# Column sums with one column of ones, y halves on VectorE, products of ones at the start, and a redrawn order

## The diff under test

Column sums: each block of 128 squared columns is now the stationary operand of a product with one column of ones, so that the sums of a block stand down the partitions. VectorE takes the largest over the 8 blocks, ScalarE puts it on a diagonal, one f32 product with ones spreads it over all partitions, and VectorE takes the largest of 128. The sums stand in `down_p` alone. For groups 0 and 1 the quotient y is multiplied on VectorE in two halves, each behind its reciprocal. TensorE first makes 18 products of ones with ones. The calls of the head, of a few places in the middle, and of the end (groups 5 to 7) are put in another order on all engines; the loop over groups 2 to 6 is as before.

```diff
+            def column_diagonal(w):
+                largest, done = ((up_largest, up_diag), (gate_largest, gate_diag))[w]
+                act.wait_ge(ident_arrived, 16)
+                act.wait_ge(largest, 1)
+                nc.scalar.activation(col_diag[:, w, :], ident[:, :], ACT.Copy, scale=col_max[:, w, 0:1])\
+                    .then_inc(done, 1)
...
+            def wkv_half(g, k):
+                dve.wait_ge(S["wkv_pool"], after("wkv_pool", "num", g))
+                dve.wait_ge(S["wkv_dve"], after("wkv_dve", f"rden{k}", g))
+                nc.vector.tensor_tensor(y_t[:, k * TW:(k + 1) * TW], num[:, k * TW:(k + 1) * TW],
+                                        rden[:, k * TW:(k + 1) * TW], ALU.mult).then_inc(y_ready, 1)
...
-            def largest_column(w):
+            def column_tops(w):
 
                 summed, done = ((up_summed, up_largest), (gate_summed, gate_largest))[w]
                 dve.wait_ge(summed, 1)
-                for c in range(2):
-                    nc.vector.reduce_max(col_max[:, w, c:c + 1], (down_p, mix_p)[c][:, :], AX.X).then_inc(done, 1)
+                nc.vector.reduce_max(col_max[:, w, 0:1], down_p[:, w * MI:(w + 1) * MI], AX.X).then_inc(done, 1)
+
+            def largest_column(w):
+                crossed, done = ((up_crossed, up_largest), (gate_crossed, gate_largest))[w]
+                dve.wait_ge(crossed, 1)
+                nc.vector.reduce_max(col_max[:, w, 1:2], down_p[:, (w + 1) * P:(w + 2) * P], AX.X).then_inc(done, 1)
                 dve.wait_ge(done, 2)
-                nc.vector.tensor_scalar(col_sq[:, w:w + 1], col_max[:, w, 0:1], col_max[:, w, 1:2], TINY,
-                                        ALU.max, ALU.max).then_inc(done, 1)
+                nc.vector.tensor_scalar(col_sq[:, w:w + 1], col_max[:, w, 1:2], TINY, None, ALU.max).then_inc(done, 1)
...
             wkv_scan_a(0)
+            column_tops(1)
             wkv_inverse(0, 1)
             wkv_inverse(0, 0)
+            wkv_half(0, 1)
             largest_column(1)
+            wkv_half(0, 0)
+            row_scales(1)
             wkv_residual(0)
+            column_tops(0)
             stats2(0)
             aggr2(0)
             var2(0)
+            prep_low(0)
+            shift2(0)
             largest_column(0)
...
+            combine(5)
             weights_factor(7)
-            masked(6, 1)
             masked(6, 0)
             attention_residual(7)
             stats4(7)
             aggr4(7)
             var4(7)
-            combine(5)
+            masked(6, 1)
             shift4(7)
...
+            def warm_up():
+
+                pe.wait_ge(setup_pool, 1)
+                for _ in range(18):
+                    nc.tensor.matmul(up_p[1][:, :], ones_b[:, :],
+                                     ones_b[:, :].unsqueeze(1).broadcast_to([P, 4, P]), start=True, stop=True)
...
-                for c in range(2):
+                for m in range(MI):
+                    c = m // (MI // 2)
                     pe.wait_ge(squares, c + 1)
                     for k in range(KH):
-                        o = nc.tensor.matmul((down_p, mix_p)[c][:, :], ones_b[:, :], squared[:, w, c, k, :],
+                        o = nc.tensor.matmul(down_p[:, w * MI + m:w * MI + m + 1],
+                                             squared[:, w, c, k, m % 4 * P:(m % 4 + 1) * P], ones_b[:, 0:1],
                                              start=k == 0, stop=k == KH - 1)
                 o.then_inc(done, 1)
+
+            def column_cross(w):
+                diagonal, done = ((up_diag, up_crossed), (gate_diag, gate_crossed))[w]
+                pe.wait_ge(diagonal, 1)
+                nc.tensor.matmul(down_p[:, (w + 1) * P:(w + 2) * P], ones_f[:, :], col_diag[:, w, :],
+                                 start=True, stop=True).then_inc(done, 1)
...
+            warm_up()
             n1_transposed(0)
             prep(0)
+            column_sums(1)
             prep(1)
-            column_sums(1)
+            prep(4)
+            column_cross(1)
             prep(2)
-            prep(3)
             y_transposed(0)
             column_sums(0)
-            prep(4)
+            prep(3)
+            column_cross(0)
+            prep(5)
             down_cross()
-            prep(5)
             n2_transposed(0)
...
             output_first(5, 0, 0)
+            output_first(5, 0, 1)
+            output_first(5, 1, 0)
             n4_transposed(6)
+            output_first(5, 1, 1)
+            output_second(5)
             logits(6)
-            ranks(6, 1)
             n3_transposed(7)
+            score_masks(7)
+            scores(7)
             choice(6)
-            score_masks(7)
-            output_first(5, 0, 1)
-            scores(7)
-            mask(6, 0)
             ranks(6, 0)
             weights_transposed(7)
             mask(6, 1)
-            output_first(5, 1, 0)
-            output_first(5, 1, 1)
+            mask(6, 0)
             readout(7)
-            output_second(5)
+            ranks(6, 1)
             output_first(6, 0, 0)
```

More of the change, by code:

```diff
@@ L48 @@
             "stats0n stats1n aggr0n aggr1n varn shiftn",
-    wkv_pool="rstd ev2 den num y rstdn",
+    wkv_pool="rstd ev2 den num rstdn",
     wkv_act="norm0 norm1 e2_0 e2_1 e1_0 e1_1 norm0n norm1n",
@@ L83 @@
     ("ffn_pe", 1): "nT gate0 up0 gate1 gate2 up1 gate3 up2 up3 down",
[1 row of a table added]
     ("ffn_act", 0): "hi tanh0 tanh1 tanh2 tanh3 tanh4 tanh5 hhi0 hhi1 hhi2 tanh6 tanh7 hhi3",
     ("ffn_act", 1): "hi tanh0 tanh1 tanh2 tanh3 hhi0 tanh4 tanh5 hhi1 tanh6 tanh7 hhi2 hhi3",
[1 row of a table removed]
[1 row of a table added]
     ("ffn_dve", 0): "lo z0 h0 z1 h1 z2 h2 z3 h3 x2",
     ("ffn_dve", 1): "lo z0 h0 z1 h1 z2 h2 z3 h3 x2",
[1 row of a table added]
     ("ffn_pool", 0): "hlo0 hlo2 hlo1 hlo3",
[3 rows of a table removed]
[3 rows of a table added]
     ("moe_dve", 5): "lo lmax diff ranked rtop onehot hm0 hm1 rsum rinv coef",
-    ("moe_dve", 6): "lo lmax diff ranked rtop onehot hm1 hm0 mlo0 mlo1 rsum rinv coef",
+    ("moe_dve", 6): "lo lmax diff ranked rtop onehot hm0 hm1 mlo0 mlo1 rsum rinv coef",
     ("moe_dve", 7): "lo lmax diff ranked rtop onehot hm0 hm1 mlo0 rsum rinv coef mlo1",
@@ L183, in flamingo_kernel @@
         col_sq = sb("col_sq", [P, 2])
+        col_diag = sb("col_diag", [P, 2, P])
         col_inv = sb("col_inv", [P, 2])
@@ L253, in flamingo_kernel @@
         rest_in = sem("rest_in")
+        y_ready = sem("y_ready")
         small_in = sem("small_in")
@@ L260, in flamingo_kernel @@
         up_summed, gate_summed = sem("up_summed"), sem("gate_summed")
+        up_diag, gate_diag = sem("up_diag"), sem("gate_diag")
+        up_crossed, gate_crossed = sem("up_crossed"), sem("gate_crossed")
         up_largest, gate_largest = sem("up_largest"), sem("gate_largest")
@@ L421, in wkv_quotient @@
                 pool.wait_ge(S["wkv_dve"], after_all("wkv_dve", ["rden0", "rden1"], g))
-                nc.gpsimd.tensor_tensor(y_t[:, :], num[:, :], rden[:, :], ALU.mult)\
-                    .then_inc(S["wkv_pool"], 1)
+                nc.gpsimd.tensor_tensor(y_t[:, :], num[:, :], rden[:, :], ALU.mult).then_inc(y_ready, 2)
             def columns(q):
@@ L511, in _ @@
             columns(0)
-            wkv_quotient(0)
+            column_root(1)
             columns(1)
             columns(2)
-            column_root(1)
             root2(0)
+            columns(3)
             column_root(0)
-            columns(3)
             butterfly(1, 0)
@@ L525, in _ @@
             wkv_weighted(1)
+            wkv_denominator(1)
             hidden_low(0, 0)
-            wkv_denominator(1)
             wkv_numerator(1)
@@ L530, in _ @@
             hidden_low(0, 1)
-            wkv_quotient(1)
             hidden_low(0, 3)
             root2(1)
+            root1(2)
             moe_norm_root()
-            root1(2)
             setup_mask()
-            setup_ident()
             root3(0)
             wkv_weighted(2)
+            setup_ident()
+            wkv_denominator(2)
             setup_expand()
-            wkv_denominator(2)
+            experts_low(0)
             hidden_low(1, 0)
-            experts_low(0)
             wkv_numerator(2)
@@ L547, in _ @@
             hidden_low(1, 2)
-            experts_low(1)
             hidden_low(1, 3)
             root4(0)
+            root2(2)
+            experts_low(1)
             experts_low(2)
-            root2(2)
             with pool.Fori(2, GROUPS - 1) as i:
@@ L569, in _ @@
             hidden_low(7, 0)
+            hidden_low(7, 1)
             mask_low(5, 1)
-            hidden_low(7, 1)
             hidden_low(7, 2)
@@ L784, in _ @@
             weight_squares(1, 1)
+            column_diagonal(1)
             down_squares(0)
-            down_squares(1)
+            row_diagonal()
             weight_squares(0, 0)
             weight_squares(0, 1)
-            row_diagonal()
+            prep_hi(0)
+            column_diagonal(0)
+            down_squares(1)
```

(150 more changed lines are left out.)

## What the kernel has to compute

```python
x = x + tanh(g_xattn[0]) * wkv(time_decay, time_first, layernorm(x), ctx)   # y = num / den, per channel over time
x = x + tanh(g_ffn[0]) * ffn(layernorm(x), SU_ug, SU_dp, Wscale_ug, Wscale_dp, W_up, W_gate, W_down)
x = x + tanh(g_xattn[1]) * attention(layernorm(x), ctx, mask)
x = x + tanh(g_ffn[1]) * experts(layernorm(x), A, Bw, Wg)

def ffn(x):                       # fwht: normalised Walsh-Hadamard transform
    x = fwht(x * SU_ug) / SCALE
    x_up = x @ W_up.T * (Wscale_ug[:INTER] * SCALE)
    x_gate = x @ W_gate.T * (Wscale_ug[INTER:] * SCALE)
    x = fwht(silu(x_gate) * x_up * SU_dp) / SCALE
    return x @ W_down.T * (Wscale_dp * SCALE)
```

## The kernel as it stood

| | |
|---|---|
| time, median of 3 runs | 261.51 us |
| the profiled execution: its time / its span | 260.05 us / 258.3 us |
| busy: PE (TensorE) | 238.3 us, 92% of the span |
| busy: DVE (VectorE) | 211.1 us, 82% |
| busy: ACT (ScalarE) | 156.2 us, 60% |
| busy: POOL (GpSimd) | 138.9 us, 54% |
| chain that ended last, by engine | PE 84%, DVE 6%, ACT 4%, DMA 3% |

### Profiler output for the unedited kernel

One profiled execution on the slowest core, in us unless ns is written; L12 is line 12 of the kernel. 1 busy time (PEld: TensorE's weight loads), 2 busy tenths in 40 slices (PEclk: granted clock), 3 DMA queues, 4 the chain that ended last, 5 costly groups with the idle time before them and its releaser, 6 DMA issues.

```text
span 258.3 us, 6170 instructions
## 1 busy us (share of the span) xinstructions
PE 238.3 (92%) x2022; PEld 198.4 (77%) x2022; DVE 211.1 (82%) x547; ACT 156.2 (60%) x347; POOL 138.9 (54%) x137
## 2 busy tenths in 40 slices
PE   0698999979999999999999999999999999998794
PEld 0344766858878988898889988998899888977573
DVE  2588899879988997899789978997899785473855
ACT  2763896369747942795269626971697264835531
POOL 5278986678962893269416942694259520651100
PEclk9999999999999999999999999999999999999999
DMA  7999500000000000100010001000100010000021
GB/s 211 418 415 411 229 3 1 3 0 1 3 0 4 0 4 0 42 0 0 0 41 0 0 0 41 0 0 0 41 0 0 0 41 3 0 3 0 10 74 41
DMA packets 3776, 13.14 MB, mean 51 GB/s; under 512 B 681, under 2 KB 1321, under 8 KB 2994
## 3 DMA queue, kind: packets, MB, share of 16 engines
q1 hardware_dynamic: 3474, 12.75, 12.7%
q10 hardware_dynamic: 288, 0.21, 0.3%
HBM read 10.87 MB, written 2.10 MB: 50 GB/s over the span
## 4 chain that ended last, share of the span: by engine, by line
PE 84%; DVE 6%; ACT 4%; DMA 3%; issue 1%; SPq 0%; POOL 0%; DVEq 0%; ACTq 0%
PE gate_p L1520 22%; PE up_p L1520 15%; PE down_p L1653 14%; PE up_p L1754 7%; PE mix_p L1705 3%; DMA raw_gate<-w_gate_t 3%; PE mix_p L1721 3%; PE tp_a L1514 3%; PE tp_b L1514 2%; PE gate_p L1569 2%; PE up_p L1569 1%; PE tp_a L1535 1%; ACT n L587 1%; DVE st L920 1%; PE mix_p L1520 1%
## 5 line engine op out<-in xcount | busy, mean ns | idle before, releaser
L587 ACT ACTIVATE n<-x_all,shift,rstd 128x256 f32 (+1 forms) x64 | 35.1, 600 | 49.3 <-DVE shift L949 36.2
L373 POOL TENSOR_TENSOR rstd<-var,neg_half 128x2 f32<-128x2 f32 x32 | 22.4, 700 | 68.5 <-DVE var L937 64.0
L490 POOL TENSOR_TENSOR h_h<-h_f,h_h 128x512 f16<-128x512 f32 x32 | 36.8, 1159 | 18.4 <-ACT h_h L726 18.3
L1653 PE MATMUL down_p<-down_h,h_h 128*128 128x256 f16 x384 | 46.6, 273 | 0.0
L1520 PE MATMUL up_p<-n2h,up_h 128*128 128x256 f16 x384 | 46.2, 273 | 0.0
L1520 PE MATMUL gate_p<-n2h,gate_h 128*128 128x256 f16 x384 | 45.7, 273 | 0.0
L1520 PEld LDWEIGHTS gate_p<-n2h,gate_h 128*128 128x128 f16 x384 | 37.4, 98 | 5.6 <-DVE n2h L1197 0.7
L1520 PEld LDWEIGHTS up_p<-n2h,up_h 128*128 128x128 f16 x384 | 37.6, 98 | 5.2 <-issue 1.1
L1653 PEld LDWEIGHTS down_p<-down_h,h_h 128*128 128x128 f16 x384 | 37.1, 98 | 5.7
L920 DVE BATCH_NORM_STATS2 st<-x_all 128x6 f32 (+1 forms) x64 | 24.0, 418 | 7.1 <-DMA x_all<-x_tok 4.2
L1037 DVE RECIPROCAL rden<-den 128x256 f32<-128x256 f32 x16 | 27.8, 1742 | 0.0
(11 more groups left out here) (209 smaller groups left out, 421.9 us busy)
## 6 DMA issues: line engine op xcount, KB each, us to landing
c_all<-ctx_tok SPq DMA_DIRECT2D x1, 2048.0 KB, 21.5
out_tok<-x_all SPq DMA_DIRECT2D x7, 256.0 KB, 2.0
x_all<-x_tok SPq DMA_DIRECT2D x1, 1536.0 KB, 15.7
v_all<-ctx_chan SPq DMA_DIRECT2D x1, 1536.0 KB, 18.8
raw_gate<-w_gate_t SPq DMA_DIRECT2D x1, 1024.0 KB, 7.3
raw_up<-w_up_t SPq DMA_DIRECT2D x1, 1024.0 KB, 9.3
raw_down<-w_down_t SPq DMA_DIRECT2D x1, 1024.0 KB, 11.4
x_all<-x_tok SPq DMA_DIRECT2D x2, 256.0 KB, 7.1
```

Source lines behind the costliest of these rows:

```text
L373: nc.gpsimd.tensor_tensor(dst, src, exponent, ALU.pow).then_inc(done, 1)
L490: nc.gpsimd.tensor_tensor(h_h[1][:, 2 * p:2 * p + 2, :], h_f[:, p % 2, :].rearrange("p (m t) -> p m t", m=2), h_h[0][:, 2 * p:2 * p + 2, : ...
L587: nc.scalar.activation(dst[:, b, :], xg(g, b), ACT.Identity, bias=shift[k][:, b:b + 1], scale=rstd[k][:, b:b + 1])\
L1653: o = nc.tensor.matmul(down_p[:, b * D:(b + 1) * D], h_h[a][:, m, b * T:(b + 1) * T], down_h[w][:, m, :], start=a == w == m == 0, stop=(a, ...
```

## On the chip

The edit hardly moved the run time (-0.47%).

The new kernel takes 259.57 us (median of 22 runs, 257.56 to 261.35) against 260.99 us before (22 runs, 259.64 to 263.05): a ratio of 0.9953, with a 95% interval of 0.9933 to 0.9973, so 1.4 us less by the medians. The 22 times of the new kernel are not one cloud. They stand in three groups, and the mean granted clock of TensorE in each run tells them apart.

| mean granted clock | runs of the new kernel | median us | runs of the kernel before (42, beside the experiments) | median us |
|---|---|---|---|---|
| 1.000 | 5 | 257.73 | 21 | 260.22 |
| 0.992 to 0.993 | 10 | 259.53 | 20 | 261.47 |
| 0.986 to 0.987 | 7 | 260.93 | 1 | 262.61 |

The account below looks back on a forecast made before the run. TensorE was taken to set the pace in head and middle loop, the last group's chain of normalisation, attention and second normalisation in the tail. 261.5 - 0.6 (head) - 0.9 (tail) = 260.0 us, between 258.2 and 261.4.

Parts of the forecast that it names:

- The products of ones save 2.1 us of slow start, of which most is spent again: Head, first transform: eighteen products before the weights land take away about 2.1 us of slow start; most is spent again.
- The sixteen loads and the cross products cost 1.8 us more: Head, column sums: 1.4 us instead of 0.86, twice, plus two cross products of about 0.35 us: 1.8 us more on TensorE.
- TensorE's wait behind the two maxima: Head: the maxima over 512 columns (1.21 us on the chain) become short, and TensorE's wait of about 1 us goes.
- The halves of y only replace GpSimd's product: Head: multiplying y in halves on VectorE only replaces GpSimd's product; no gain of its own was counted.
- The head gains 1.3 us, of which only 0.6 arrive because VectorE is nearly full: Head: 2.1 + 1.0 - 1.8 = 1.3 us, 0.6 kept, as VectorE is nearly full from 20 to 49 us.
- The tail gains 0.9 us: Tail: rank products (1.33 us) and combining group 5 (0.89 us) leave the way; of 2.2 us, 0.9 kept.

## Review

### Why the prediction was right about the time and wrong about where it comes from

Forecast were 260.0 us (258.2 to 261.4), faster with a chance of 0.67; measured were 259.57 against 260.99 before, a ratio of 0.9953 (0.9933 to 0.9973), so faster. The main cause of the outcome is the head, which became some 2.4 us shorter by the medians (2.0 to 2.25 us in three traces, at the last group's FFN residual) by three parts, less what falls of TensorE's clock took back. At full clock the time went from 260.22 to 257.73 us. On the kernel before, the products of ones alone brought 0.65 us; the new column sums on top of them 0.7 us; the rest of the change, that is the halves of y and the orders, 1.15 us. Of that rest the halves are about 1.0 us, since the new kernel with y back on GpSimd took 258.88 us against 257.90 (both with seven more products of ones in TensorE's idle time in the tail). The new tail order is 0.1 us at most. Each part is uncertain by about 0.2 us (the kernel before took 260.25 us at full clock in one set of runs and 260.08 in another), and holds for the order in which the parts were put in; the new order of the head by itself was not tested.

- **The products of ones save 2.1 us of slow start, of which most is spent again: right, for other reasons.** They run at half speed first (loads 0.43 us apart), and the first four passes then take 1.96 us where they took 3.40 without them; put ahead of the kernel before they brought its eight passes from 5.52 to 3.67 us, 1.85 of the 2.1 us. But TensorE then waits, 1.3 us for ScalarE's squares in the new order, or 1.3 us for y on GpSimd in the old one. So 0.65 to 0.8 us are left. The views read a granted clock of 1.00 through the start, but the trace's clock record begins only at 5.10 us, where the spacing changes (in the kernel before at 13.31 us, amid the eight passes, whose products start 0.85 us apart ahead of it and 0.43 us apart behind it); ahead of that only the spacing shows the half speed. The Trainium skill says on its page "TensorE: Matmul & The Clock Gate" (What's actually happening) that the default state is throttled and activity releases it; this trace's spacing agrees (0.43 us, later 0.22).
- **The sixteen loads and the cross products cost 1.8 us more: the step that failed by its size.** I priced a load at the 98 ns of its record. The sixteen overlap: they start 25 ns apart, and sixteen sums keep the chain for 0.38 us where it had 0.86; a cross product takes 0.22 us on the chain and not 0.35. So for each weight TensorE spends 0.60 us (0.38 + 0.22) where it spent 0.86 (0.43 + 0.43): 0.26 us less, not 0.9 us more. The other half of that step was right: TensorE's wait behind the two maxima, put at about 1 us, was 0.8 us and is gone. The same page of the Trainium skill (LDWEIGHTS) gives a load of P columns as about P / 1.2 ns, by which I estimate 107 ns for 128 columns; that is near the record of one load (96 ns), and some four times the spacing measured here (25 ns).
- **The halves of y only replace GpSimd's product: wrong.** GpSimd needs 1.27 us in one piece after the second reciprocal, and its queue delays it in group 1. The halves take 0.36 to 0.42 us each on VectorE, and in group 1 the first one runs between the two reciprocals. With y back on GpSimd the kernel took 1.0 us more.
- **The head gains 1.3 us, of which only 0.6 arrive because VectorE is nearly full: wrong.** Between the profiles before and after, the head was 2.1 us shorter at the second norm of group 0; 1.7 us had arrived at the logits of group 0, and 2.0 at the last group's FFN residual.
- **The tail gains 0.9 us: wrong.** Twelve rank products (1.33 us) and the combining of group 5 (0.89 us) were moved out of the way of group 7. The first transposes of group 7 then came 4.18 us after its FFN residual instead of 4.46, but that was lost again by its attention residual (10.22 against 10.27 us), and ahead of the last normalisation the second mask of group 6 took the place of the combining, on VectorE (0.70 us) and ScalarE (0.62). With the old tail order put back the time at full clock was 257.85 us against 257.73, and from that FFN residual to the last combination the new order took 25.12 us without a fall, the old one 25.03 to 25.05.
- **Not foreseen: the clock.** In 17 of 22 runs the mean clock was below 1.00; where such a run was profiled, the clock fell for about 3 us after a sparse stretch of TensorE, once, and twice at a mean of 0.986. By the groups of times a fall costs 1.4 to 1.8 us in the new kernel, and by the traces 1.5 us in the tail (26.66 us with it, 25.12 without). All four profiles with a fall have one at this place, 1.4 to 1.7 us after an idle time of 1.75 to 1.76 us; two profiles with the same idle time (1.76 and 1.77 us) have none, so the idle time alone does not decide it. With seven products of ones in it, two profiles have no fall, and of 16 runs 11 were at full clock and none was at 0.986, against 5 of 22 and seven; so filling it makes falls rarer, by counts from different sets of runs. Where the other five fell, no trace shows. Why the new kernel falls more often than the one before (17 of 22 against 21 of 42) is open: the idle time at this place is about the same in both (1.75 and 1.77 us). One rival is the products of ones at the start: the kernels that have them, and nothing in the idle time, fell in 35 of 47 runs, those without them in 25 of 51. That is a count, and no run here tests it.

That the time came near was luck: a sum of two terms, 0.6 for the head and 0.9 for the tail, met the outcome of three others: about 2.4 us for the head, 0.1 at most for the tail, and 1.2 given back by the clock (1.8 us lost to falls in a mean run of the new kernel, 0.65 before).

### What to carry to other kernels

Price a run of short products by the spacing of their loads in the trace, not by the duration of one load. When one wait is shortened, look at which wait ends next: here the parts gave 0.65 to 1.0 us each, because y, the squares and the maxima took turns. And when times fall into groups, compare runs of one granted clock first; a few products of nothing in an idle stretch of TensorE can be worth more than a new order around it (medians of 257.90 us with them over four runs, 259.57 without; the new order was worth 0.1 us at most).

### What the runs showed of the hardware that was not expected

- Bf16 weight loads of 128 columns started 25 ns apart beside single-column products, though each is on record with about 96 ns (sixteen in 0.56 us, from the start of the first to the end of the last).
- The granted clock fell to 0.50 for about 3 us after 1.75 us without work and a few sparse products, in some executions and not in others; in the two profiles with seven products of 512 columns (1.67 us) in that stretch it stayed at 1.00.
- At the start of the program products took twice their time (0.43 instead of 0.22 us apart). The trace's clock record begins only at 5.10 us, where the spacing changes; the 1.00 that the views give ahead of it is no measurement.
